# Products that nobody reads, placed in TensorE's waits

**Profiler page.** How to read it: one execution, slowest core, us unless ns; L and a number is a source line. 1 busy time by engine, 2 the same in 40 slices (tenths; PEclk the granted TensorE clock), 3 DMA queues, 4 the chain that set the end, 5 groups by cost and what they waited for, 6 DMA issues and landing times.

```text
span 335.6 us, 7976 instructions
## 1 busy us (share of the span) xinstructions
PE 237.8 (71%) x2086; PEld 215.1 (64%) x2087; DVE 248.1 (74%) x1024; ACT 211.3 (63%) x735; POOL 167.6 (50%) x265
## 2 busy tenths in 40 slices
PE   0434467698756247999999988631199999999960
PEld 0223357565645136999888877521199998989960
DVE  3899994488999900368999999988158777777770
ACT  2086672498999842357887767544367777777720
POOL 6056660678484000033878788897114454445450
PEclk9855555599999755899999999855589999999995
DMA  7710000000000600000011811312222324233200
GB/s 208 208 45 1 0 0 2 0 1 3 0 0 2 242 12 0 2 2 3 33 64 37 307 40 67 110 49 95 82 81 81 105 82 111 75 104 81 88 28 0
DMA packets 15860, 20.55 MB, mean 61 GB/s; under 512 B 3264, under 2 KB 13764, under 8 KB 15568
## 3 DMA queue, kind: packets, MB, share of 16 engines
q1 hardware_dynamic: 13040, 13.77, 14.0%
q0 software_dynamic: 2784, 6.37, 5.4%
HBM read 12.56 MB, written 8.01 MB: 61 GB/s over the span
## 4 chain that ended last, share of the span: by engine, by line
PE 41%; DVE 35%; ACT 8%; issue 7%; DMA 3%; POOL 1%; SPq 1%; ACTq 0%; DVEq 0%
PE bank L1538 11%; PE bank L1548 10%; DVE h_all L859 5%; DVE work L991 3%; DVE work L995 3%; PE bank L1347 2%; PE bank L1312 2%; DVE ring L1036 2%; DMA x_all<-x 2%; PE bank L1431 2%; DVE x_all L1067 2%; DVE h_all L864 1%; DVE st L844 1%; DVE st L1043 1%; PE bank L1409 1%
## 5 line engine op out<-in xcount | busy, mean ns | idle before, releaser
L581 POOL DMA_INDIRECT out<-h_all,vb_all x39 | 38.1, 978 | 53.8 <-DVE h_all L1235 52.2
L1538 PE MATMUL bank<-vb_all,rk_all 128*128 128x128 f32 x312 | 45.2, 290 | 0.1
L1548 PE MATMUL bank<-m_all,h_all 128*128 x312 | 42.1, 278 | 2.2 <-issue 1.0
L1214 DVE TENSOR_SCALAR h_all<-bank,b_sb 128x128 f32<-128x128 f32 x78 | 23.9, 346 | 25.3 <-PE bank L1538 19.7
L1548 PEld LDWEIGHTS bank<-m_all,h_all 128*128 128x128 f32 x312 | 38.2, 193 | 3.5 <-issue 3.4
L1538 PEld LDWEIGHTS bank<-vb_all,rk_all 128*128 128x128 f32 x312 | 39.4, 198 | 0.6 <-ACT vb_all L803 0.3
L564 POOL DMA_INDIRECT bucket<-work,slot_i x32 | 31.7, 992 | 7.6 <-issue 6.0
L547 POOL TENSOR_TENSOR ring<-ring,mods 128x256 f32<-128x256 f32 x16 | 11.6, 725 | 39.7 <-DVE ring L1036 39.7
L803 ACT ACTIVATE vb_all<-bank,ln_b_sb,ln_g_sb 128x128 f32<-128x128 f32 x39 | 17.9, 459 | 21.0 <-PE bank L1530 20.0
L799 ACT ACTIVATE rk_all<-rkT_all 128x512 f32 x39 | 24.5, 633 | 7.3 <-issue 6.8
L810 ACT ACTIVATE h_all<-bank,b_sb 128x128 f32<-128x128 f32 x78 | 24.2, 364 | 4.9 <-issue 2.8
(11 more groups left out here) (249 smaller groups left out, 840.7 us busy)
## 6 DMA issues: line engine op xcount, KB each, us to landing
vb_all<-bucket SPq DMA_DIRECT2D x39, 130.0 KB, 2.1
x_all<-x SPq DMA_DIRECT2D x8, 256.0 KB, 5.3
rkT_all<-w_t SPq DMA_DIRECT2D x1, 2048.0 KB, 8.9
m_all<-w_t SPq DMA_DIRECT2D x1, 2048.0 KB, 8.6
bucket<-blank SPq DMA_DIRECT2D x1, 1040.0 KB, 5.1
out<-h_all,vb_all POOLq DMA_INDIRECT x39, 2.2
bucket<-work,slot_i POOLq DMA_INDIRECT x32, 2.5
h_all<-b SPq DMA_DIRECT2D x1, 512.0 KB, 3.5
```

The costliest lines, as they stand in the source:

```text
L581: pool.indirect_dma_start(out=out_rows, out_offset=bass.IndirectOffsetOnAxis(ap=tile_rows[u][:, COL_ID:COL_ID + 1].bitcast(U32), axis=0), ...
L1214: ins = dve.tensor_scalar(hidT[u % 2][:, c * P:(c + 1) * P], bank[2 + u % 2][:, c * P:(c + 1) * P], b1_sb[:, c:][:, bass.ds(e // P, 1)], 0 ...
L1538: ins = pe.matmul(bank[2 + 2 * half + u % 2][:, at * P:(at + 1) * P], w1_tile[:, u % 4, c * P:(c + 1) * P], zT[u % 2], start=True, stop=True)
L1548: ins = pe.matmul(bank[6 + u % 2][:, 0:D], hidT[u % 2][:, c * P:(c + 1) * P], w2_rows[:, c * D:][:, bass.ds(e, D)], start=(c == 0), stop=( ...
```

**Starting point.**

| what | value |
|---|---|
| median of 3 runs | 337.74 us |
| the profiled execution: its time, its span | 337.38 us, 335.6 us |
| TensorE busy | 237.8 us, 71% |
| VectorE busy | 248.1 us, 74% |
| ScalarE busy | 211.3 us, 63% |
| mean granted clock of TensorE | 0.832 |
| chain that ended last | PE 41%, DVE 35%, ACT 8%, issue 7% |

**Reference program.**

```python
h = layernorm(x) * (1 + ca) + sa            # x: (2, 2048, 128); sa..gb from silu(c) @ wmod
x = x + ga * attn(h)
h = layernorm(x) * (1 + cb) + sb
x = x + gb * ffn(h)

# attn: chunked gated delta rule
v, gate, beta = (xf @ Ww.T) * beta, sigmoid(xf @ Wg.T), sigmoid(xf @ Wb.T)
decay = -exp(A_log) * softplus(xf @ Wa.T + dt_bias);  rk = xf / norm(xf);  wk = rk shifted by one
M = tril(beta * wk @ wk.T * exp(dec_i - dec_j), -1)
A = solve_triangular(eye + M, eye);  v = A @ v;  w = A @ (wk * beta * exp(dec))
for each chunk:
    v_new = v - w @ S
    o = (rk * exp(dec)) @ S + attn @ v_new
    S = S * exp(dec_last) + (wk * dw).T @ v_new
out = x + (o * gate) @ W_out.T

# ffn: every token goes to the one of 8 experts with the highest affinity
y = xs + relu(layernorm(xs, g[e], b[e]) @ w1[e].T + b1[e]) @ w2[e].T + b2[e]
out = alpha * y + (1 - alpha) * xs
```

**Patch.** A helper issues matmuls of 512 columns in bf16 into a bank that is free at the time; nothing reads what they write. They stand at five places of TensorE's program: in the first stage after each wait for a normalised piece, after the last v product behind the steps 20 to 30 of the elimination and the first block inverses, at the end of each of the five early join steps, at the end of each of the four drain steps, and between the parts of the schedule. The vector engine's program only records the semaphore values of its elimination steps.

```diff
+        elimination_steps = []
+        IDLE_FRONT, IDLE_JOINS, IDLE_TAIL = 6, 4, 5
...
+            del elimination_steps[:]
             for j in range(Q - 1):
...
+                elimination_steps.append(solved[0])
...
+            def idle_products(count, to):
+
+                for _ in range(count):
+                    pe.matmul(bank[to][:, 0:4 * P], ident_bf[:], ones_bf[:].unsqueeze(1).to_broadcast([P, 4, P]),
+                              start=True, stop=True)
...
+            pe.wait_ge(s_const, N_CONST)
+            for i in range(2):
+                pe.wait_ge(s_var1, i + 1)
+                idle_products(6, 2)
             for g in range(0, NG, 2):
+                pe.wait_ge(s_h, g + 1)
+                idle_products(5, IDLE_FRONT)
+                pe.wait_ge(s_h, g + 2)
+                idle_products(3, IDLE_FRONT)
                 rk_transposes(g)
                 rk_transposes(g + 1)
...
+            for j in range(20, Q - 1):
+                pe.wait_ge(dve_sem, elimination_steps[j])
+                idle_products(2, IDLE_JOINS)
+            pe.wait_ge(s_inv, 1)
+            idle_products(6, IDLE_JOINS)
             pe.wait_ge(s_inv, 2)
...
                 if n in JOIN64:
                     join64(JOIN64.index(n))
+                if n < 0:
+                    idle_products(2, IDLE_JOINS)
+                if n >= NCH:
+                    idle_products(3, IDLE_TAIL)
...
+            idle_products(4, IDLE_TAIL)
+            pe.wait_ge(s_rows, 1)
+            idle_products(4, IDLE_TAIL)
             pe.wait_ge(s_sched, 1)
+            idle_products(14, IDLE_TAIL)
             pe.wait_ge(s_w2in, 16)
```

**Forecast.** The change could only raise TensorE's clock where TensorE carries the path, not shorten VectorE or ScalarE work. Terms: 337.7 - 1.6 - 1 - 1.5 - 0.9 = 332.7 us, range 327.5 to 337 us.

**Effect.** Change in run time: -1.3%.

The kernel with the change takes 334.0 us (median of 4 runs, 332.55 to 334.37) against 337.74 us before (336.27 to 338.87). The ratio is 0.987, 95% interval 0.9839 to 0.990. The medians differ by 3.7 us; the ratio means 4.4 us, in an interval of 3.4 to 5.4 us. The profiled execution's span is 332.1 us, before 335.6 us; the mean granted clock rose from 0.832 to 0.892.

A forecast was written before the change was run, and what follows sets the result against it.

The forecast's parts named there:

- the expert stage: Start of the expert stage: 22 products fit ahead of the first tile, first sixteen pieces run at full clock; 1.6 us gained.
- the drain: Drain: affinities take 0.58 us at full clock against 0.99 us; 1 us gained.
- the joins: Triangular solve: 28 products delay the first join 2.4 us, 0.8 us showing; clock perhaps held through the joins; net 1.5 us gained.
- the first stage: First stage: clock raised before 48 us takes about 1.7 us off logits and transposes; 0.9 us counted, eight products in line.
- Price of a product: A 512-column bf16 product on TensorE should take 0.43 us at half clock and 0.21 us at full.
- case for a slower kernel: Clock stays half, products stand in the path before last transposes and at joins: 342 us; slower by over 1% given 0.05.

**Why the prediction was right, and where it was not.**

**The main cause.** The kernel fell from 337.74 us to 334.0 us because TensorE's clock is back at 2.4 GHz earlier in two places where its 128x128 products carry the path. At the end of the joins it rises near 131 us and not near 137 us, worth 2.0 us up to the last `v_new` (the subtraction v - w @ S of the recurrence); at the start of the expert stage it is up before the first tile, and the first sixteen pieces of the first layer take 2.05 us and not 3.42 us, with the stretch from the last scatter of rows into the buckets to the end 1.2 us shorter. A kernel with only the 32 products of these two places, ten at the end of the early join steps and 22 around the schedule, took 335.0 us against 337.96 us (ratio 0.9906, interval 0.9872 to 0.9939). With all 116 products cut to 8 columns, and every wait kept, the kernel took 339.08 us against 337.96 us, ratio 1.0019 (0.9996 to 1.0042), and its mean granted clock was 0.833, as before (0.832). So it is the clock and not the waits.

**The sum.** Forecast were 332.7 us and a range of 327.5 to 337 us, made of 1.6 us for the expert stage, 1 us for the drain, 1.5 us for the joins and 0.9 us for the first stage. The result is 1.3 us above the forecast, and inside the range. Of the four terms one stands, somewhat too large (the expert stage); one is zero (the drain); one had nearly the right size for a wrong reason (the joins), which was luck; and one is not shown (the first stage).

**Price of a product: right.** For 512 columns it was read from products of 256 columns as 0.43 us at half clock and 0.21 us at full; measured are 0.43 us and 0.216 us.

**Expert stage: right, somewhat too large.** 1.6 us forecast; the stretch from the last scatter to the end gave 1.2 us in the whole change and 1.4 us with the schedule's 22 products alone (99.0 us against 100.4 us). The term took sixteen pieces at full clock as twice the 0.89 us that eight later ones take; they took 2.05 us. The products fit in the wait: the first tile's transpose starts right behind them, the second tile's still waits 0.28 us for its load, and the first layer starts 7.4 us after the last scatter as it did before (240.29 us after 232.91 us, before 242.64 us after 235.18 us).

```profile
234.10 5.36 PE L1300 MATMUL bank<-ones_bf,ident_bf 128*128 128x512 bf16 x18 [2.50 <-DVE sched_i L1199]
239.29 0.27 PE L1561 MATMUL bank<-ident,vb_all 128*128 128x128 f32 x1
239.84 0.33 PE L1561 MATMUL bank<-ident,vb_all 128*128 128x128 f32 x1 [0.28 <-DMA vb_all<-bucket]
```

**Drain: wrong, 1 us forecast and 0 measured.** The failed step is that affinities at full clock would shorten the drain. The forecast had them go from 0.99 us to 0.58 us each. The clock fell near 216 us and stayed at half until near 230 us, so the last three groups of them still take 0.99 us or more, and twelve products of 0.43 us at half clock stand between them. Neither matters: the last scatter starts 23.9 us after the last `v_new` in all eight kernels, before, after and the six variants. As the traces read, which no run of its own tested, GpSimd sets the end of it with a scatter of 0.96 us each 1.27 us, the last six of them in a row both before and after. In the kernel before, VectorE released the fourth last of them just as GpSimd came free (231.37 us). Of the kernel after:

```profile
230.38 0.96 POOL L566 DMA_INDIRECT bucket<-work,slot_i  x1 [0.30 <-issue]
231.65 0.96 POOL L566 DMA_INDIRECT bucket<-work,slot_i  x1 [0.30 <-issue]
```

The chain of the kernel before ran through VectorE and TensorE in the drain, with the affinities in it, but it ended in the last scatters and a landing of 2.52 us. The forecast took the affinities' time as time of the kernel and did not ask which of the two ends last.

**Joins: near in size, wrong in mechanism.** 1.5 us forecast, 2.0 us measured. The forecast put the gain on the 28 products behind the solve, that the clock might hold through the joins. It did not: they delayed the first join from 114.5 us to 116.5 us, about as forecast (2.4 us), the clock fell near 121 us, and with these 28 alone the kernel was slower, 339.54 us against 338.14 us (ratio 1.0035, interval 1.0003 to 1.0067). The gain is that of the ten products at the end of the join steps, which stand where TensorE waited for ScalarE's copies before the recurrence; with these alone the kernel took 336.2 us against 338.14 us (ratio 0.9947, interval 0.992 to 0.9974). In the three kernels with these ten at 512 columns the clock rose 20.5 to 21.5 us after the solve's end, in the five others 26.5 to 28.6 us after it. The forecast had these ten only in its case for a slower kernel, as a cost of 1 us; that cost is real, as six of them stand in the chain for 2.5 us in place of 1.4 us of waits, and the clock gave back more.

**First stage: not shown.** 0.9 us was forecast, of about 1.7 us that a raised clock would take off the logits and transposes. Both the gain and the price of the products in line were larger. The two groups of sixteen logit pieces shrank by 3.0 us, from 3.58 us and 3.52 us to 2.15 us and 1.96 us, but the eight products between them stood in the chain for 3.21 us, most of it at half clock. From the first logit to the last the kernel took 8.5 us, before 8.9 us. The second group in the chain of the kernel before:

```profile
53.35 3.52 PE bank L1312 x16
```

The clock then fell again in the gate arithmetic and was back near 66.1 us, before near 65.6 us. The solve ended 0.3 us earlier than before, less than the 0.5 us by which the input came earlier. With the 44 products of the first stage alone the ratio was 0.9988 (0.9962 to 1.0014). Up to 1 us may be in it: in that kernel's trace the eight products met full clock and took 1.75 us, and the solve's end came at 109.9 us. In the whole change it came at 110.5 us, and in the six kernels without these products or with 8 columns at 110.8 to 112.1 us. One profile each can't settle the size.

**The other side.** The case for a slower kernel was that the clock stays at half and the products stand in the path. Two parts of it happened, at the solve and before the last transposes, but the gains at the joins and the experts were larger.

**What to carry to other kernels.**

Filling TensorE's waits paid here where the filler ended just before dense 128x128 products that carry the path, and where the wait was real. To try it elsewhere, look in the clock by windows for the moment of the rise, and put the filler in the gaps of the microseconds before it. Filler ahead of the 32x32 and 64x64 joins, which wait for ScalarE's copies, held a clock that nobody used: 28 products there made the kernel 1.2 us slower by its ratio, in an interval of 0.1 to 2.3 us. Before a term for a faster engine is counted, find in the trace what ends last in that stretch: here the drain ends with GpSimd's scatters, as the traces read, and its length did not move.

**What was not expected of the hardware.**

The same program position met the clock in either state: eight fillers of the first stage took 1.75 us in the kernel with that stage's products alone and 3.21 us in the whole change, with identical instructions ahead of them. The parts are not additive to the half microsecond either: alone, the ten of the joins, the 28 behind the solve, the 22 of the schedule and the 44 of the first stage sum to about -1.8 + 1.2 - 0.4 - 0.4 = -1.4 us, without the drain's part, which was not run alone, and the whole gave -4.4 us by its ratio; with intervals of about 0.9 us on each, this stays open.
